# Two dense tiles' products one block earlier, and row statistics and a count on ScalarE, in a graph network kernel

**Profiler page.** The page is one execution under the profiler, slowest core; times in us unless marked ns, Lnnn a source line. Parts: engine busy times, 40 slices in busy tenths (PEclk is TensorE's granted clock), DMA queues, the critical chain, the costliest instruction groups (busy, mean ns, idle before and its releaser), DMA issues.

```text
span 1833.7 us, 41466 instructions
## 1 busy us (share of the span) xinstructions
PE 1533.9 (84%) x15354; PEld 1036.6 (57%) x15454; DVE 1247.0 (68%) x3389; ACT 472.0 (26%) x1156; POOL 1026.9 (56%) x928
## 2 busy tenths in 40 slices
PE   3745999998799999757989898989898989888885
PEld 3733666556667677624555555555565656555553
DVE  7989997705899998545656566565656565656555
ACT  7154555101222222221212212130202031212000
POOL 1500000593855442057777777777777777777771
PEclk9976999998699999868989998999897989898987
DMA  4301300231000000032222222222222222222320
GB/s 122 103 1 57 134 37 16 102 123 38 23 26 26 25 24 16 1 104 80 80 77 81 78 79 78 80 77 78 80 77 78 80 79 77 79 79 79 81 80 20
DMA packets 59733, 121.81 MB, mean 66 GB/s; under 512 B 17411, under 2 KB 42214, under 8 KB 58311
## 3 DMA queue, kind: packets, MB, share of 16 engines
q0 software_dynamic: 41536, 87.42, 17.2%
q1 hardware_dynamic: 18052, 32.56, 5.2%
HBM read 102.68 MB, written 17.24 MB: 65 GB/s over the span
## 4 chain that ended last, share of the span: by engine, by line
PE 43%; DVE 18%; POOL 15%; issue 14%; DMA 6%; ACT 2%; DVEq 2%; POOLq 0%; ACTq 0%; SPq 0%
PE bank L1912 14%; POOL arena L638 13%; PE bank L1731 7%; PE bank L1968 6%; DMA arena<-table_scratch,arena 5%; PE bank L1929 4%; DVE oh_words L923 4%; PE bank L1915 3%; DVE oh_words L938 2%; PE bank L1708 2%; PE bank L1735 2%; POOL H L610 1%; DVE ew1C L933 1%; DVE arena L768 1%; PE bank L1748 1%
## 5 line engine op out<-in xcount | busy, mean ns | idle before, releaser
L638 POOL DMA_INDIRECT arena<-table_scratch,arena x782 | 762.9, 976 | 326.1 <-issue 303.3
L1912 PE MATMUL bank<-arena 128*128 128x304 bf16 (+15 forms) x3381 | 507.3, 280 | 99.7 <-DMA arena<-table_scratch,arena 74.7
L1912 PEld LDWEIGHTS bank<-arena 128*128 128x128 bf16 x3381 | 263.2, 102 | 179.0 <-issue 41.3
L1538 ACT COPY wide<-bank 128x494 f32<-128x494 f32 (+1 forms) x115 | 65.4, 568 | 703.8 <-PE bank L1915 690.8
L1179 DVE TENSOR_TENSOR arena<-arena 128x80 bf16<-128x80 bf16 (+1 forms) x322 | 62.5, 236 | 265.3 <-PE bank L1915 265.3
L1731 PE MATMUL bank<-arena,H 128*128 128x400 bf16 x1200 | 234.0, 336 | 0.0
L1915 PEld LDWEIGHTS bank<-arena 128*16 128x16 bf16 x782 | 67.0, 86 | 188.1 <-issue 151.3
L1183 DVE TENSOR_SCALAR arena<-iota_h,arena 128x256 bf16<-128x256 int16 x782 | 172.6, 301 | 0.0
L1708 PE MATMUL bank<-oh_words 128*128 128x50 bf16 x4200 | 144.8, 192 | 28.0 <-DVE oh_words L938 26.1
L617 POOL DMA_INDIRECT H<-table_scratch,H x90 | 123.1, 1368 | 77.7 <-PE bank L1819 50.3
L1968 PE MATMUL bank<-arena,H 128*128 128x380 bf16 x750 | 164.3, 327 | 0.0
(11 more groups left out here) (289 smaller groups left out, 2042.9 us busy)
## 6 DMA issues: line engine op xcount, KB each, us to landing
arena<-table_scratch,arena POOLq DMA_INDIRECT x782
spill_scratch<-arena SPq DMA_DIRECT2D x4, 2500.0 KB, 8.0
arena<-spill_scratch SPq DMA_DIRECT2D x4, 2500.0 KB, 9.6
table_scratch<-H SPq DMA_DIRECT2D x5, 480.0 KB, 2.9
table_scratch<-wide SPq DMA_DIRECT2D x1, 1600.0 KB, 7.4
out_dram<-oh_words SPq DMA_DIRECT2D x24, 64.0 KB
H<-table_scratch,H POOLq DMA_INDIRECT x90
edge_scratch<-arena SPq DMA_DIRECT2D x1, 1160.2 KB
```

The lines of the kernel that those rows point to most:

```text
L638: g.indirect_dma_start(ring[:, n, :], None, table3, bass.IndirectOffsetOnAxis(ap=idxs[:, n:n + 1], axis=0)).then_inc(landed[n // RJ], 16)
L1912: t_.matmul(bank[q % 2][:, 0:RK3 * QD].rearrange("p (k d) -> p k d", d=QD)[:, :, a0 - q * QD:a1 - q * QD], row, moving[:, :, a0 - d0:a1 - d0],
```

**Old kernel.**

| quantity | value |
|---|---|
| median of 3 runs | 1833.1 us (1831.17 to 1835.26) |
| the profiled execution's own time | 1835.47 us |
| its span in the trace | 1833.7 us |
| TensorE busy | 1533.9 us, 84% |
| VectorE busy | 1247.0 us, 68% |
| ScalarE busy | 472.0 us, 26% |
| GpSimd busy | 1026.9 us, 56% |
| mean granted TensorE clock | 0.908 of full speed |

**Reference program.**

```python
E, N, F = 103125, 3125, 128
h = relu((x - mean(x)) / sqrt(var(x) + 1e-5))        # row statistics of x
# part 0: two graph convolutions, then weighted sums over edges
h = segment_sum((h * out_norm)[src] , dst) @ W1 * in_norm + b1
...
x = x + segment_sum(h[src] * eweight, dst)
# part 1: relational convolution with 16 edge types, and a time-weighted one
agg = mean of x_norm[src] over each (dst, type)      # [N, 16, F]
x_rgcn = einsum('nrd,rdo->no', agg, W) + h @ root + bias
x_time = segment_sum(msg * w, dst) / deg             # w = exp(-0.1 * td), scaled to sum 1
out = layernorm(relu(x_rgcn + x_time @ tp_w + tp_b)) * gamma + beta
x = x + out
```

**Patch.** The diff has two parts. First, the dense tiles' products move from the last block (after chunks 14 and 22) to the block before it (after chunks 14 and 30), and the results and stores follow in the new order: tiles GT-3, GT, GT+1, GT-2, GT-1. Second, in the prelude ScalarE computes each row's sum with an accumulating Identity, the negated mean, and the sum of squared differences with an accumulating Square, 51 activations in all, in place of VectorE's `bn_stats` and `bn_aggr`; and the count `matched[:, 0:1]` is an accumulating Identity on ScalarE in place of a `tensor_reduce` on VectorE.

```diff
                     sp.dma_start(table3.rearrange("(t p) f -> p t f", p=P)[:, i * TP:(i + 1) * TP, :],
                                  H3[:, i * TP:(i + 1) * TP, :]).then_inc(s_table, 16)
                 sp.sem_inc(s_out, 16)
-                with sp.Fori(0, GT - 1) as b:
+                with sp.Fori(0, GT - 2) as b:
                     sp.wait_ge(s_res, b + 1)
                     sp.dma_start(out[ds(b * P, P), :], outt).then_inc(s_out, 16)
-                for n, tile in enumerate((*range(GT, NT), GT - 1)):
-                    sp.wait_ge(s_res, GT + n)
+                for n, tile in enumerate((*range(GT, NT), GT - 2, GT - 1)):
+                    sp.wait_ge(s_res, GT - 1 + n)
                     rows = min(P, N - tile * P)
                     sp.dma_start(out[tile * P:tile * P + rows, :], outt[0:rows, :]).then_inc(s_out, 16)
                 sp.wait_ge(s_out, 16 + 16 * NT)
...
             v.tensor_tensor(degT, bounds[:, 1:P + 1], bounds[:, 0:P], ALU.subtract).then_inc(s_degT, 1)
             v.tensor_copy(iota_h, iota_i)
 
-            dve.wait_ge(s_x, 32)
-            for t in range(NT):
-                last = v.bn_stats(stats[:, t, :], xN[:, t, :])
-            ch.step(last)
-            ch.here()
-            for t in range(NT):
-                last = v.bn_aggr(aggr[:, t, :], stats[:, t, :])
-            ch.step(last)
-            ch.here()
-            v.tensor_scalar(sc1, aggr[:, :, 1], LN_EPS, None, ALU.add).then_inc(s_lnv, 1)
+            dve.wait_ge(s_below, PD + 1 + 2 * NT + 1)
+            v.tensor_scalar(sc1, aggr[:, :, 1], 1.0 / F, LN_EPS, ALU.mult, ALU.add).then_inc(s_lnv, 1)
 
             dve.wait_ge(s_hmm, 2 + HSTEPS)
             v.tensor_copy(hist, bank[1][0:HL, 0:HH]).then_inc(s_hist, 1)
...
             ch.step(v.scalar_tensor_tensor(wDW, keyD_i, 1.0, okW[:, WT - DX:WT, :], ALU.add, ALU.mult))
             ch.here()
             ch.step(v.tensor_scalar(keyDW, wDW, -1.0, None, ALU.add))
-            v.tensor_reduce(matched[:, 0:1], okW.rearrange("p t c -> p (t c)"), AX_X, ALU.add)
             ch.here()
             dve.sem_inc(s_keys, 1)
 
...
             ch.here()
             ch.step(v.tensor_tensor(lnscale, sc1, onorm, ALU.mult))
             ch.here()
-            v.scalar_tensor_tensor(lnbias, aggr[:, :, 0], -1.0, lnscale, ALU.mult, ALU.mult).then_inc(s_lnr, 1)
+            v.tensor_tensor(lnbias, aggr[:, :, 0], lnscale, ALU.mult).then_inc(s_lnr, 1)
 
             dve.wait_ge(s_matchps, 1)
             ch.step(v.tensor_scalar(complete, bank[3][0:1, 0:5], float(E), None, ALU.is_equal))
...
 
                     gathered_block(p * 2 - 1, lambda: dense_group(p), key_onehots)
                     gathered_block(p * 2, lambda: dense_times(p), lambda w0, w1: None)
-                gathered_block(GT - 2, lambda: None, lambda w0, w1: None)
+
+                block_columns(GT - 2)
+                for u in range(len(BUF)):
+                    onehots(GT - 2, u)
+                    if u == 2:
+                        result_begin(GT - 3, GT - 3)
+                    if u == 3:
+                        result_end(GT - 3)
+                        store(GT - 3, GT - 3)
+                    if u == 4:
+                        result_begin(GT - 2, GT)
+                    if u == 5:
+                        result_end(GT - 2)
+                        store(GT - 2, GT)
                 block_columns(GT - 1)
                 for u in range(len(BUF)):
                     onehots(GT - 1, u)
-                    if u > 1 and u - 2 <= DT:
-                        tile = GT - 2 if u == 2 else GT + u - 3
-                        result_begin(GT - 4 + u, tile)
-                        result_end(GT - 4 + u)
-                        store(GT - 4 + u, tile)
+                    if u in (1, 3):
+                        seq, tile = (GT - 1, GT + 1) if u == 1 else (GT, GT - 2)
+                        result_begin(seq, tile)
+                        result_end(seq)
+                        store(seq, tile)
                 result_begin(NT - 1, GT - 1)
                 result_end(NT - 1)
                 store(NT - 1, GT - 1)
...
             act.wait_ge(s_startw, 16)
             a.copy(ixw, startw).then_inc(s_ixw, 1)
 
+            sums, moments = PD + 1, stats.rearrange("p t k -> p (t k)")
+            unused = [moments[:, k * F // 2:(k + 1) * F // 2].bitcast(BF16) for k in range(2)]
+            act.wait_ge(s_x, 32)
+            for t in range(NT):
+                if t > 1:
+                    act.wait_ge(s_below, sums + t - 1)
+                a.activation(unused[t % 2], xN[:, t, :], ACT.Identity, accum_out=aggr[:, t, 1:2]).then_inc(s_below, 1)
+            act.wait_ge(s_below, sums + NT)
+            a.activation(aggr[:, :, 0], aggr[:, :, 1], ACT.Identity, scale=-1.0 / F).then_inc(s_below, 1)
+            act.wait_ge(s_below, sums + NT + 1)
+            for t in range(NT):
+                if t > 1:
+                    act.wait_ge(s_below, sums + NT + t)
+                a.activation(unused[t % 2], xN[:, t, :], ACT.Square, bias=aggr[:, t, 0:1],
+                             accum_out=aggr[:, t, 1:2]).then_inc(s_below, 1)
+
             act.wait_ge(s_wexp, 1)
             a.activation(ew_exp, ew_rows, ACT.Exp, bias=tw[0:EP, 6:7], scale=tw[0:EP, 5:6],
                          accum_out=tw[0:EP, 7:8]).then_inc(s_twsum, 1)
...
                     a.copy(to[:, w0:w1], bank[4 + u % 4][:, 0:w1 - w0]).then_inc(s_tpf, 1)
                     u += 1
 
+            every = okW.rearrange("p t c -> p (t c)")
+            a.activation(every, every, ACT.Identity, accum_out=matched[:, 0:1]).then_inc(s_match, 1)
             act.wait_ge(s_lnv, 1)
             act.wait_ge(s_sqd, 1)
             a.activation(sc2, sc2, ACT.Sqrt).then_inc(s_sqr, 1)
...
                     a.copy(aggD[:, R:RK3, ds(b * DN - DN, DN)],
                            bank[2][:, R * DN:DK].rearrange("p (k d) -> p k d", d=DN)).then_inc(s_dac, 1)
 
-                def block(b, more, dense=None):
+                def block(b, seq, more, dense=None, last_pair=False):
 
                     built = 0
                     for q in range(QN):
...
                             dense_window(dense, built)
                             built += 1
                         if q == 0:
-                            act.wait_ge(s_rels, b * (R // 4))
+                            act.wait_ge(s_rels, seq * (R // 4) + R // 4)
                         window(b, q, more)
                         if q == 1:
-                            root_of(b - 1)
-                        if q and q <= DT and not more:
-                            root_of(GT - 2 + q)
+                            root_of(seq)
+                        if q == 3 and last_pair:
+                            root_of(seq + 1)
                     assert dense is None or built == DW
 
                 for q in range(QN):
                     window(0, q, True)
                 ends(0)
                 with act.Fori(1, DG + 1) as p:
-                    block(p * 2 - 1, True, p)
+                    block(p * 2 - 1, p * 2 - 2, True, p)
                     ends(p * 2 - 1)
-                    block(p * 2, True)
+                    block(p * 2, p * 2 - 1, True)
                     dense_sums(p)
                     ends(p * 2)
-                block(GT - 2, True)
+                block(GT - 2, GT - 3, True, None, True)
                 ends(GT - 2)
-                block(GT - 1, False)
+                root_of(GT - 1)
+                block(GT - 1, GT, False)
                 ends(GT - 1)
                 root_of(NT - 1)
             with act.Else():
...
                     mm.then_inc(s_tps, 1)
                     u += 1
 
-            pe.wait_ge(s_match, 1)
+            pe.wait_ge(s_match, 2)
             t_.matmul(bank[3][:, 0:5], onesf, matched, start=True, stop=True).then_inc(s_matchps, 1)
 
             fast = is_fast(pe)
...
                     pe.wait_ge(s_dac, p)
                     block(p * 2 - 1, builds)
                     block(p * 2, applies)
+                def dense_tiles(n):
+                    if n in (14, 30):
+                        dense_product(GT - 2 + (n - 14) // 16, (n - 14) // 16)
+
                 pe.wait_ge(s_dac, DG + 1)
-                block(GT - 2, lambda n: None)
-
-                def dense_tiles(n):
-                    if n in (14, 22):
-                        dense_product(GT - 1 + (n - 14) // 8, (n - 14) // 8)
-
-                block(GT - 1, dense_tiles)
+                block(GT - 2, dense_tiles)
+                for n in range(BLC):
+                    chunk(GT - 1, n, False)
+                    if n == RJ - 1:
+                        block_product(GT, GT - 2)
                 block_product(NT - 1, GT - 1)
             with pe.Else():
                 pe.wait_ge(s_htd, -(-NT // 4))
```

**Predicted.** The prediction took VectorE to bound the prelude and TensorE's waits for VectorE's results to lengthen the last block. From 1833.1 us, minus 6 for the prelude and minus 8 for the tail gave 1819 us, between 1813 and 1826.

**After the run.** The kernel now needs 0.79% less time.

| | before | after |
|---|---|---|
| median | 1831.17 us (1827.49 to 1835.26, 5 runs) | 1816.14 us (1814.19 to 1821.32, 5 runs) |
| the profiled execution's own time | 1835.47 us | 1821.32 us |
| its span in the trace | 1833.7 us | 1819.4 us |
| TensorE / VectorE busy | 1533.9 / 1247.0 us | 1543.1 / 1237.9 us |
| ScalarE / GpSimd busy | 472.0 / 1026.9 us | 490.7 / 1026.1 us |

The ratio of after to before is 0.9921, with a 95% interval of 0.9898 to 0.9943: 14.5 us less, at least 10.

A forecast was written before the change was run, and what follows sets the result against it.

The forecast's parts named there:

- The prelude, forecast at minus 6: Prelude: VectorE bounds it, so moving statistics and count to idle ScalarE saves 6 us.
- only 5.4 us of it: Prelude: VectorE drops 6.9 us, but the last window gather keeps decoding from starting much before 85.5, so 5.4 us stay.
- 0.5 us each: Prelude, ScalarE: estimated cost per activation with accumulator read; 50 fill roughly 25 us, ending close to 82.
- the 1 us that VectorE should have waited for ScalarE's exponentials: Prelude: with the count on ScalarE, its exponentials finish about 1 us too late for VectorE.
- Passing it on to the end: Behind the prelude: VectorE and TensorE work without slack, so the prelude's minus 6 us reaches the end.
- The tail, forecast at minus 8: Last two blocks: moving both dense products one block earlier saves 8 us net.
- The minus 13: Last block: one TensorE wait of 7.54 us and one product near 6 us leave it, some 13 us.
- The plus 5: Tail: about 5 us return, as the crowded block ends later and the next product waits for the second dense result.
- The way to slower: Late x or activations at twice the estimate cancel the prelude's gain, crowded results delay the tail: 1837 us; slower 0.05.

The follow-up runs named there:

- the prelude alone: Against the kernel before, only the row statistics and the count move to ScalarE, dense products staying in the last block: median 1822.6 us, ratio 0.9969.
- the square root first: Against the whole change, ScalarE takes the first dense result's square root ahead of its fourth window copy: ratio 0.9923 to the kernel before.
- the tail alone: Against the kernel before, only the dense products, their results and the stores move, the prelude staying as before: median 1822.5 us, ratio 0.9961.

**Why the prediction was right.**

The main cause of the result is two independent savings of like size. With the row statistics and the count alone moved to ScalarE the kernel took 5.7 us less than before (ratio 0.9969, interval 0.9954 to 0.9984); with the dense tiles' products alone moved one block earlier it took 7.1 us less (0.9961, 0.9945 to 0.9976); with both, 14.5 us less (0.9921, 0.9898 to 0.9943). By the medians it is 8.5, 8.6 and 15.0 us. The forecast was 6 and 8 us, 1819 us in all; the median measured is 1816.14 us. Of those 2.9 us, 1.9 are the kernel before, which was taken at 1833.1 us (3 runs) and has a median of 1831.17 in five. The prelude's mechanism held; the tail's 8 us came out of two terms that were both too small, and that part of the agreement is luck.

**The prelude, forecast at minus 6.** The mechanism held. VectorE had run without a gap from the histogram through the statistics into the decoding of the window words, and drops 6.9 us there. The forecast that the landing of the last window gather would allow only 5.4 us of it was right in kind: the decoding started 5.05 us earlier, at 85.90 instead of 90.95, after a new wait of 1.58 us for that gather, and the chain of waits now runs through GpSimd's gathers. The count brought 1.1 to 1.7 us more, read against a kernel with the count left on VectorE. The first one-hot of the first part came at 112.58 instead of 119.58.

Two terms were off, and only one of them bears on the time, by 1 us at the most. The activations were priced at 0.5 us each with the accumulator's read, so that ScalarE would end close to 82; they took about 0.29 us each (Identity) and 0.385 us (Square with a bias for each row), and ended at 73.41, after which ScalarE was idle for 8.4 us. VectorE never waited for them, so that error cost the forecast nothing. And the 1 us that VectorE should have waited for ScalarE's exponentials was too much: with the whole change they end at 108.85 and VectorE used them at 109.04 without a wait, with the prelude alone it waited 0.39 us, and 0.78 us in the kernel that differs from the whole change only by a square root taken earlier in the tail. The Trainium skill, in "ScalarE: Activation LUTs", section "Table sets: the hidden batching unit", says that cheap functions such as identity and copy are in every table set; the trace agrees as far as it goes: no table load stands between the Sign, Identity, Square and Exp activations up to 83 us.

**Passing it on to the end.** The forecast said that VectorE and TensorE have no slack behind the prelude. The times agree with that: with the prelude alone 6.6 us at the first one-hot (112.98) became 5.7 us at the end by the ratio and 8.5 by the medians, and its first gather of the second part was issued 7.6 us earlier (786.2 instead of 793.8). In the trace of the whole change a part was lost on the way: between the hidden layer's last transformation and the second pass TensorE stood 2.68 us without a releaser, in a place where the trace of before shows no wait, and the weighted one-hots of the first part began at 435.1 instead of 438.6, only 3.5 us earlier. At the start of the gathers 5.2 us were left (788.6 and 793.8). What that gap costs in the median of the runs is not known.

**The tail, forecast at minus 8, as minus 13 and plus 5.** The mechanism was seen: VectorE's results, of about 10 us each, are what TensorE waited for in the last block, since one-hots are built at most one group ahead, and the next product waits for the second dense result. The sizes were wrong in both terms.

The minus 13 was one such wait and one product of near 6 us. One wait of 7.5 us did leave the last block, but two products left it, of 5.1 and 5.8 us (at 1776.18 and 1795.31 before): 18.5 us. Of this, 4.8 us came back in the same block as the wait for the second dense result, and 2.8 us because the product behind that wait (tile GT-2) took 8.1 instead of 5.3 us, with a granted clock of 0.59 instead of 1.00 of full speed. Another 2.7 us are spread over the chunks, and the block took 45.92 us instead of 59.45, 13.5 us less. That this equals the forecast's 13 is a coincidence of those items.

The plus 5 was mis-sized most. The block before the last grew by 8.7 us in the trace of the whole change (46.89 from 38.23), by 6.7 to 7.5 us in three other kernels with the same products in it. The forecast saw a block paced by gathers at 1.25 us each, with room to spare on TensorE and VectorE. TensorE's waits for gathers there came to 6.0 us before (2.79, 1.58 and 1.66), and the two products took 11.8 us (from 1726.05 to 1731.10, and from 1749.50 to 1756.28). Nor was the room used up: TensorE still waited 2.9 us for gathers (0.43 and 2.49), and its waits for VectorE, busy with the extra result, grew from 0.8 to 4.1 us (1.17 and 2.90). The second product comes after chunk 30, behind the last wait for gathers, so that its 6.8 us have nothing in that block to hide behind. In all 8.7, 4.8 and 2.8 us came back, 16.3 us where the forecast had 5.

With 13.5 less 8.7 the trace of the whole change gives 4.9 us for the tail; with the tail's part alone the stretch was 9.4 us shorter than before, the ratio says 7.1 and the medians 8.6. The forecast's 8 us lie inside the interval of 4.4 to 10.1.

**The way to slower.** It needed x to land late or the accumulating activations to cost twice the estimate. The first of them started at 55.97, 0.11 us after the start of the cast before it and without a wait, so x was there; and they cost less than the estimate, not more.

**What stays open.** ScalarE takes the square root of the first dense result only behind its fourth window copy, and VectorE waited 5.07 us for it. With the root put ahead of the copy the wait was 0.27 us, but the time did not change beyond its interval (0.9923 beside 0.9921), which is wide enough to hide 3 us. The stretch of the last two blocks varied from 88.26 to 92.81 us among kernels whose code there is the same or differs only by that order. A part of it goes with the granted TensorE clock: the product of tile GT-2, behind its wait of 4.5 to 4.8 us, took 8.1 us at 0.59 with the whole change, 8.1 at 0.62 with the count left on VectorE, 7.1 at 0.72 with the square root first and 6.9 at 0.73 with the tail alone, and the last block took 45.9, 44.9, 43.9 and 43.3 us, in the same order. Why the clock differed from trace to trace was not isolated.

**What to carry to other kernels.**

Work moved from a busy engine to an idle one brings the time up to the next releaser and no more: look in the timeline for what lands next (here the last gather, 1.58 us behind the freed VectorE) before counting the whole of it. A product or a result that is moved out of the last stage can be free only where the stage that takes it still waits for something later; the second dense product, put behind that stage's last wait, had nothing to hide its 6.8 us behind (read from the trace; no run moved it alone). The room in a stage is the sum of the waits that the moved work can fill, here 6.0 us for products of 11.8 us: add it up before moving work there, and look at every engine that the work needs. Where two parts are changed at once, price them apart and by repeated runs, since one trace of each (97.7 to 92.8, or to 88.3 us) can mislead by several microseconds.

**What the runs showed of the hardware.**

An accumulating activation of 128x128 f32 to bf16 costs less than its two rows suggest. Its ACTIVATE lasts 0.29 us and its accumulator read 0.19 us, but they overlap with their neighbours, and the next pair starts 0.29 us later; with a bias for each row, 0.385 us.

A change of ScalarE's table cost 1.29 us from the start of the load to the next activation (103.57 to 104.86), and the load started 0.02 us after the accumulator read before it had ended. The Trainium skill, in "ScalarE: Activation LUTs", section "What ACT_TABLE_LOAD costs", gives 1283 ns for the load and 1380 ns more for a drain. The load agrees; the drain is not seen in this trace, and the measurement decides.

TensorE's extra wait in the middle of the kernel stood in the traces of the three kernels that hold both parts or nearly all of both. TensorE after, in the timeline:

```profile
321.85 1.22 PE L1783 MATMUL bank<-W1s,wide 128*128 128x128 f32 x4 [2.75 <-DVE wide L1038]
325.75 2.49 PE L1754 MATMUL bank<-arena,H 128*128 128x400 bf16 x7 [2.68 <-issue]
```

and with the prelude alone:

```profile
322.43 1.22 PE L1769 MATMUL bank<-W1s,wide 128*128 128x128 f32 x4 [2.75 <-DVE wide L1038]
323.44 4.81 PE L1740 MATMUL bank<-arena,H 128*128 128x400 bf16 x14
```

The granted clock was 0.50 of full speed around this place in both, which is the lower of the two levels, 1.2 GHz; TensorE had been idle for 1.3 and 2.75 us just before. With the root put ahead of the window copy the gap was 2.96 us, with the count left on VectorE 2.98 us; with the tail alone 0.22 us, and before none. Of the gaps of 2.96 and 2.98 us the profile names a VectorE instruction (L449) as the releaser; with the prelude alone TensorE started 2.2 us ahead of the same instruction (323.44 and 325.66), so it did not need it. The instruction queue moved a packet near 323.0, 324.0 and 324.5 us in the three kernels with the gap, as the gap begins. In the three without it the packet came near 318.8, 325.0 and 325.5 us, about 1 us ahead of TensorE's older wait of 2.75 us. That fits a load of TensorE's instructions that falls in one program into a wait that is there anyway and in the other does not; no run isolated it. The Trainium skill, in "Runtime: NRT & Kernel Launch", section "Instruction fetch mechanics", says that fetching is mostly hidden, but that a taken branch to code outside the current window forces a fetch before the engine goes on.
